# The sum over a head's sixteen scaled rows: a tree of four additions in place of one reduction

## The chip, the cores and the metric

One core of one Trainium2 chip runs the whole kernel. The metric is the device time of the execution in microseconds (us). One execution was profiled; its engines are called TensorE (PE, with its weight loads PEld), VectorE (DVE), ScalarE (ACT), GpSimd (POOL) and SyncE (SP).

## The reference, cut to what matters

Two layers on 4096 tokens of width 64, in two batches of 2048. Layer 0 is an embedding lookup, an attention with a bias and a mixture of experts; layer 1 is a relu attention and then the block in which the change lies, a memory of product keys:

```
scores, idx   = top 16 of 64 on each of two halves, for 8 heads
final_scores  = softmax(top 16 of the 16 x 16 sums of the two halves)
ind           = the 16 rows of a table of 4096 rows a head that belong to them
k = einsum('bnhk,bnhkd->bnhd', kv_scores, keys_table[ind])
v = einsum('bnhk,bnhkd->bnhd', kv_scores, values_table[ind])
out = causal softmax attention of q over k, v, per head; then @ Wo
```

So each token and head has one key and one value, each a weighted sum of 16 rows of a table. Keys and values of a row lie side by side in the input that the kernel calls `memory` (128 floats a row).

## The kernel before

The part in question is the last block of `memory`. The 4096 tokens are 32 tiles of 128 tokens (token on the partition). A tile has 8 heads, and a head of a tile is a slot; 256 slots follow one another in an order that the class `Plan` writes out once, and each engine walks the same list of steps and picks its own part. Per tile, six heads are gathered and two are dense.

- **Gathered heads.** `pool_program` on POOL issues 16 indirect DMAs a head (L1276), each of which fetches one table row for each of the 128 tokens into one sixteenth of `rowbuf[g % 3]` (three buffers, RING = 3, of 128 x 16 x 128 floats). Its row numbers lie in `row`, in SBUF. Before gather g it waits for `s_acc`, which says that the sum of gather g - 2 - 1 has been taken, so that its buffer is free. There are 192 gathers of 16 DMAs, 3072 in all; the first three are issued beside the relu attention, all others in the last block. ACT (step `scale`, L1493) multiplies each of the 16 rows by its weight from `mixw`, in place and in two halves of eight. DVE (step `mix`, L1704) then sums the 16 rows into `acc`; PE transposes the key half, ACT copies both halves out to `keys` and `vals`.
- **Dense heads.** PE spreads the weights over all 4096 rows of the head's table (L1337 to L1341), ACT takes the exponential (L1474), DVE masks it (L1697) and PE multiplies with the table (L1355), which SP streams in. No work of POOL.
- **Choosing.** DVE finds the tops, candidates and row numbers for a later tile, spread over the slots (`halves`, `candidates`, `choose`, `weigh` with `normalise`, `rows` with `find_rows`, `ranks`). `split` (L1688 to L1690) cuts the dense heads' exponents in three bf16 parts.
- **Attention.** Scores of a slot on PE (L1386), maximum on DVE (L1718), exponential on ACT (L1512), transposes (L1404) and products (L1412) on PE. Extent grows from 1 to 16 blocks over the 16 tiles of a batch and starts again with tile 16.

The sum in question is one instruction:

```
nc.vector.tensor_reduce(acc[g % AHEAD][:, :], rowbuf[g % RING][:, :, :].rearrange("p m w -> p w m"), AX.X,
                        ALU.add).then_inc(s_acc, 1)
```

It reads, for each of the 128 columns, 16 numbers that lie 128 floats apart. `link(ins)` in the diff issues an instruction of DVE and waits on DVE for its end.

Of the kernel before, what the change touches and what calls it, by code (L numbers as in the profile page):

```python
# [12 lines left out]
ALU = mybir.AluOpType  # L13
# [988 lines left out]
class Plan:  # L1002
# [6 lines left out]
    def __init__(self):  # L1009
        self.slots = [(t, hd) for t in range(TILES) for hd in self.heads(t)]  # L1010
        self.number = {at: n for n, at in enumerate(self.slots)}
        self.gathered = [at for at in self.slots if at[1] < GATHER]
# [3 lines left out]
        self.wide, self.narrow, self.part, self.unit = {}, {}, {}, {}  # L1016
        nw = nn = npart = 0
        for step in self.early + self.late:
# [3 lines left out]
            elif step[0] == "spread":  # L1022
                self.wide[step] = nw
                self.unit[step[1:]] = len(self.unit)
                nw += 1
            elif step[0] in ("similar", "turned", "query"):
                self.narrow[step] = nn
                nn += 2 if step[0] != "query" else 1
            elif step[0] in ("keys", "joined", "projected"):
                self.narrow[step] = nn  # L1030
                nn += 1
            elif step[0] == "values":
                self.narrow[step] = nn
                self.part[step] = npart
                chunks = -(-extent(self.slots[step[1]][0]) // 4)
                nn += chunks
                npart += chunks

    def heads(self, t):
        dense, rest = list(range(GATHER, HEADS)), list(range(GATHER))  # L1040
        if t < 2 or not dense:
            return rest + dense
        out = []
        for k, hd in enumerate(dense):
            out += rest[k * GATHER // DENSE:(k + 1) * GATHER // DENSE] + [hd]
        return out

    def first_dense(self, t):
        return self.number[t, GATHER] if DENSE else t * HEADS + HEADS - 1

    def choosing(self, t):
# [3 lines left out]
        if DENSE:  # L1055
            steps += [("ranks", t)]
        return steps

    def steps(self):
        beside = {n: [] for n in range(-1, len(self.slots))}  # L1060
        units = {n: [] for n in range(-1, len(self.slots))}
        closing = {n: [] for n in range(-1, len(self.slots))}
        free = free_units = 0
        for t in range(TILES):
# [3 lines left out]
            if DENSE:  # L1068
                for k in range(UNITS):
                    units[begin + k * (at - 2 - begin) // UNITS].append((t, k))  # L1070
                closing[at - 2].append(("gained", t))
                beside[begin - 1] += [("turned", t), ("split", t)]
# [21 lines left out]
        for n, (t, hd) in enumerate(self.slots):  # L1094
# [5 lines left out]
            half = (len(units[n]) + 1) // 2  # L1100
            block(units[n][:half])
# [8 lines left out]
            block(units[n][half:])  # L1110
# [10 lines left out]
        return out + [("values", n), ("head", n), ("joined", TILES - 1), ("projected", TILES - 1)]  # L1121

# [6 lines left out]
def memory(nc, A, out, c, sb, ps, sem, h, xn, xT, ident, ident16, causal, s_gathered, norm_block, relu_attention):  # L1129
# [22 lines left out]
    left = sb("left", [P, HEADS, NK], F32, c)  # L1152
# [3 lines left out]
    headi = sb("headi", [P, HEADS, TOPK], I32, c)  # L1156
    cand = sb("cand", [P, HEADS, NC], F32, c)
    candi = sb("candi", [P, HEADS, NC], U16, c)
# [8 lines left out]
    placei = sb("placei", [P, NC], I32, c)  # L1167
    placefew = sb("placefew", [P, NFEW], U16, c)
    candfew = sb("candfew", [P, HEADS, NFEW], U16, c)
    HH = GATHER // 2  # L1170
    few, many = HH * TOPK // 2 * NFEW, HH * TOPK // 2 * NC
    found = sb("found", [P, max(few + many, 2 * NK * TOPK if DENSE else 0)], U16, c)
# [4 lines left out]
    if DENSE:  # L1177
        XW = DENSE * P
        sel = sb("sel", [P, 32, P], BF16, c)
        less = sb("less", [P, DENSE, 2, NK], F32, c)  # L1180
        ranked = sb("ranked", [P, DENSE, 2, NK], F32, c)
        lessT = sb("lessT", [P, XW], F32, c)
        part = [[sb(f"part{k}{m}", [P, XW], BF16, c) for m in range(4)] for k in range(2)]
        grown = [sb(f"grown{k}", [P, CH], F32, c) for k in range(2)]
        TR = 2
        TW = DENSE * 4 * W
        tab = [xn[:, :, :].rearrange("p t d -> p (t d)")[:, k * TW:(k + 1) * TW].rearrange("p (i w) -> p i w", i=DENSE)
               for k in range(TR)]
        kd = sb("kd", [P, DENSE, D], F32, c)
        step32 = sb("step32", [P, NK, TOPK], U16, c)  # L1190
        differ = found[:, 0:2 * NK * TOPK].rearrange("p (a k r) -> p a k r", a=2, r=TOPK)
        nearest = sb("nearest", [P, 2, NK], F32, c)
        zed = sb("zed", [P, DENSE, 2, TOPK], U16, c)
        count = sb("count", [P, DENSE, TOPK], F32, c)
        chosen = sb("chosen", [P, DENSE, NC], F32, c)
        down = sb("down", [P, DENSE, TOPK], F32, c)
        downi = sb("downi", [P, DENSE, TOPK], I32, c)
# [15 lines left out]
    w3 = sb("w3", [P, 4, D], F32, c)  # L1213
# [16 lines left out]
    def numbers(pool):  # L1230
        nc.gpsimd.iota(headi[:, :, :], [[NK * NK, HEADS], [0, TOPK]], base=0, channel_multiplier=0).then_inc(s_iota, 1)
        nc.gpsimd.iota(placei[:, :], [[1, NC]], base=0, channel_multiplier=0).then_inc(s_iota, 1)
        if DENSE:
            nc.gpsimd.iota(step32[:, :, :], [[32, NK], [0, TOPK]], base=0, channel_multiplier=0).then_inc(s_iota, 1)
            nc.gpsimd.iota(downi[:, :, :], [[0, DENSE], [-1, TOPK]], base=TOPK, channel_multiplier=0).then_inc(s_iota, 1)
            nc.gpsimd.memset(sel[:, :, :], 0.0).then_inc(s_sel, 1)
            pool.wait_ge(s_sel, 1)
            lower = sel[0:NK, :, :].rearrange("k j (a b) -> k j a b", b=2)
            nc.gpsimd.affine_select(out=lower, in_=lower, compare_op=ALU.not_equal, fill=1.0, base=0,
                                    pattern=[[-1, 32], [0, NK], [-32, 2]], channel_multiplier=1).then_inc(s_sel, 1)  # L1240
            upper = sel[NK:P, :, :].rearrange("k j (a b) -> k j a b", b=2)
            nc.gpsimd.affine_select(out=upper, in_=upper, compare_op=ALU.not_equal, fill=1.0, base=0,
                                    pattern=[[0, 32], [-1, NK], [0, 2]], channel_multiplier=1).then_inc(s_sel, 1)
# [6 lines left out]
    def places(dve):  # L1250
        dve.wait_ge(s_iota, 4 if DENSE else 2)
        nc.vector.tensor_copy(headrow[:, :, :], headi[:, :, :])
        nc.vector.tensor_copy(place[:, :], placei[:, :])
        if DENSE:
            nc.vector.tensor_copy(down[:, :, :], downi[:, :, :])
# [12 lines left out]

    def pool_program(pool, turns):
        for g in turns:  # L1270
# [4 lines left out]
            for m in range(TOPK):  # L1275
                pool.indirect_dma_start(rowbuf[g % RING][:, m, :], None, A["memory"],  # L1276
                                        bass.IndirectOffsetOnAxis(ap=row[t % 2][:, hd, m:m + 1], axis=0)
                                        ).then_inc(s_gathered[g % RING], 16)

    def sync_program(sp):  # L1280
        for step, *at in plan.late:
            if step == "spread" and at[1] % UNITS_A_CHUNK == 0:
                t, k = at
                n = t * 8 + k // UNITS_A_CHUNK
                if n >= TR:
                    sp.wait_ge(s_gain, (n - TR + 1) * UNITS_A_CHUNK)
                whole = A["memory"].rearrange("(h p j) w -> p h j w", h=HEADS, p=P)
                j = n % 8 * 4
                sp.dma_start(tab[n % TR][:, :, :], whole[:, GATHER:HEADS, j:j + 4, :].rearrange("p h j w -> p h (j w)")
                             ).then_inc(s_tab[n % TR], 16)  # L1290
# [6 lines left out]
    def tensor_program(pe, steps):  # L1297
# [5 lines left out]
        for step, *at in steps:  # L1303
# [13 lines left out]
            elif step == "turned":  # L1317
                t, v = at[0], plan.narrow[here]
                pe.wait_ge(s_rank, t + 1)
                for k, frm in enumerate((less, ranked)):  # L1320
                    bank = narrow(v + k)
                    for m in range(DENSE):
# [3 lines left out]
            elif step == "spread":  # L1326
# [7 lines left out]
                b = w % 2 * 2 * CH  # L1334
                for m in range(UJ):
                    j = k * UJ + m
                    nc.tensor.matmul(S[:, b + m * XW:b + (m + 1) * XW], sel[:, j, :], rank[:, :], start=True, stop=True)  # L1337
                    to = S[:, b + CH + m * XW:b + CH + (m + 1) * XW]
                    nc.tensor.matmul(to, sel[:, j, :], hi[:, :], start=True, stop=False)  # L1339
                    nc.tensor.matmul(to, sel[:, j, :], mid[:, :], start=False, stop=False)  # L1340
                    last = nc.tensor.matmul(to, sel[:, j, :], lo[:, :], start=False, stop=True)  # L1341
                last.then_inc(s_wide, 1)
            elif step == "gain":
                t, k = at
                u = plan.unit[t, k]
                n = t * 8 + k // UNITS_A_CHUNK
                if k == 0 and t > 0:
                    pe.wait_ge(s_kd, t)
                if k % UNITS_A_CHUNK == 0:
                    pe.wait_ge(s_tab[n % TR], 16 * (n // TR + 1))  # L1350
                pe.wait_ge(s_widec, plan.wide["spread", t, k] + 1)
                for m in range(UJ):
                    j = k * UJ + m
                    for i in range(DENSE):
                        last = nc.tensor.matmul(dense[:, i * W:(i + 1) * W],  # L1355
                                                grown[u % 2][:, (m * DENSE + i) * P:(m * DENSE + i + 1) * P],
                                                tab[n % TR][:, i, j % 4 * W:(j % 4 + 1) * W],
                                                start=(j == 0 and i == 0), stop=(j == 31), skip_group_check=True)
                last.then_inc(s_gain, 1)
            elif step == "keys":  # L1360
# [3 lines left out]
                if hd < GATHER:  # L1364
# [3 lines left out]
                else:  # L1368
                    pe.wait_ge(s_kd, t + 1)
                    frm = kd[:, hd - GATHER, :]  # L1370
# [65 lines left out]
    def scalar_program(act, steps):  # L1436
        for step, *at in steps:
# [17 lines left out]
            elif step == "turned":  # L1455
                t, v = at[0], plan.narrow[here]
                hi, _, _, rank = part[t % 2]
                if t >= 2:
                    act.wait_ge(s_gain, (t - 1) * UNITS)
# [3 lines left out]
                nc.scalar.activation(hi[:, :], tp[v % 2][:, 0:XW], ACT.Copy)  # L1463
                nc.scalar.activation(lessT[:, :], tp[v % 2][:, 0:XW], ACT.Copy).then_inc(s_tpc, 1)
                act.wait_ge(s_tp, v + 2)
                nc.scalar.activation(rank[:, :], tp[(v + 1) % 2][:, 0:XW], ACT.Copy).then_inc(s_tpc, 1)
            elif step == "spread":
# [6 lines left out]
                nc.scalar.activation(grown[u % 2][:, 0:UJ * XW], S[:, b:b + UJ * XW], ACT.Exp).then_inc(s_grown, 1)  # L1474
            elif step == "gained":
                t = at[0]
                act.wait_ge(s_gain, (t + 1) * UNITS)
                act.wait_ge(s_norm, t + 1)
                for i in range(DENSE):
                    hd = GATHER + i  # L1480
# [5 lines left out]
            elif step == "scale":  # L1486
# [4 lines left out]
                for m in range(half * TOPK // 2, (half + 1) * TOPK // 2):  # L1491
                    rows = rowbuf[g % RING][:, m, :]
                    last = nc.scalar.activation(rows, rows, ACT.Copy, scale=mixw[t % 2][:, hd, m:m + 1])  # L1493
                last.then_inc(s_scaled, 1)
            elif step == "keys":
# [3 lines left out]
                if hd < GATHER:  # L1499
# [46 lines left out]
    def vector_program(dve, steps):  # L1546
# [3 lines left out]
        def halves(t, piece):  # L1550
# [9 lines left out]
            if DENSE and piece == 1:  # L1560
                m = (GATHER - 4) * 2 * NK
                last = nc.vector.tensor_tensor(less[:, :, :, :].rearrange("p i a k -> p (i a) k"),
# [254 lines left out]
```

## Time and profile before

| | |
|---|---|
| median of 3 runs | 4915.23 us (4908.36 to 4934.87) |
| profiled execution, its own time | 4902.93 us |
| its span, first to last instruction | 4901.2 us |
| mean granted TensorE clock | 0.812 |
| busy: PE, DVE, ACT, POOL | 74%, 66%, 49%, 63% |
| stretch in which POOL issues the gathers | 867.8 to 4851.2 us |

The profiled execution is 12.3 us shorter than the median of the runs. The busy share of POOL leaves out what its sequencer does between two DMAs, so an engine at 63% need not have been free for the other 37%: the idle column beside a group says how the gaps ended.

### The profile page before, as it was taken

What the parts mean: (1) busy time and instruction counts of PE and PEld (TensorE: products, weight loads), DVE (VectorE), ACT (ScalarE), POOL (GpSimd) and SP (SyncE); (2) the same over time, 40 slices, a digit from 0 to 9 for tenths busy, and PEclk for the clock granted to TensorE, in tenths of its full rate; (3) what the DMA queues carried; (4) which work ended last, traced back from release to release, by engine and by line L of the source; (5) the groups of instructions that cost most, each with busy time, mean ns of one, the idle gap of its engine ahead of it and who ended that gap; (6) DMA issues with size and microseconds to landing.
All of it is one profiled execution on the core that took longest, in us unless ns stands there. A gap on an engine that the chain in (4) does not pass through costs nothing.

```text
span 4901.2 us, 66980 instructions
## 1 busy us (share of the span) xinstructions
PE 3615.3 (74%) x20748; PEld 2718.3 (55%) x20748; DVE 3244.7 (66%) x10177; ACT 2392.2 (49%) x6337; POOL 3100.7 (63%) x3194
## 2 busy tenths in 40 slices
PE   2996443756677677888888886666677778888898
PEld 1774332545455555666666665444555556666676
DVE  3555136287776777777777777766667777777753
ACT  2443120334454455555556655444445555555665
POOL 2000223477777777777777777777777777777774
PEclk9997665877767778888889997667777888888998
DMA  3000010133343334443433333334433434333331
GB/s 35 0 0 11 31 9 5 37 93 92 88 91 87 87 87 87 87 87 87 87 83 87 85 80 91 87 88 87 87 87 87 90 84 87 87 88 87 87 88 38
DMA packets 184031, 351.74 MB, mean 72 GB/s; under 512 B 64016, under 2 KB 66704, under 8 KB 183568
## 3 DMA queue, kind: packets, MB, share of 16 engines
q0 software_dynamic: 101376, 204.68, 22.9%
q1 hardware_dynamic: 82320, 143.05, 9.4%
q8 instruction: 155, 2.54, 0.2%
q14 instruction: 180, 1.47, 0.1%
HBM read 342.19 MB, written 5.31 MB: 71 GB/s over the span
## 4 chain that ended last, share of the span: by engine, by line
POOL 34%; DVE 16%; PE 13%; issue 12%; ACT 5%; DMA 0%; POOLq 0%; ACTq 0%; DVEq 0%
POOL rowbuf L1276 34%; DVE acc L1704 4%; PE S L1386 3%; ACT rowbuf L1493 3%; PE mix L1412 3%; PE dense L1355 3%; DVE grown L1697 1%; DVE nearest L1661 1%; DVE row L1639 1%; DVE found L1630 1%; PE tp L1404 1%; DVE topi L1572 1%; DVE left L1557 1%; DVE topi L1559 1%; DVE found L1659 1%
## 5 line engine op out<-in xcount | busy, mean ns | idle before, releaser
L1276 POOL DMA_INDIRECT rowbuf<-in_memory,row x3072 | 2964.9, 965 | 1083.5 <-issue 929.1
L1493 ACT ACTIVATE rowbuf<-rowbuf,mixw 128x128 f32<-128x128 f32 x3072 | 936.3, 391 | 217.8 <-DMA rowbuf<-in_memory,row 215.9
L1386 PE MATMUL S<-keys,qt 64*128 64x512 f32 (+3 forms) x1280 | 638.1, 623 | 255.3 <-DVE grown L1697 252.7
L1704 DVE TENSOR_REDUCE acc<-rowbuf 128x128 f32<-128x2048 f32 x192 | 701.6, 3654 | 162.4 <-ACT rowbuf L1493 161.8
L1355 PE MATMUL dense<-xn,grown 128*128 128x128 f32 x4096 | 691.9, 324 | 86.2 <-DVE grown L1697 86.2
L1697 DVE SCALAR_TENSOR_TENSOR grown<-S,grown 128x512 f32<-128x512 f32 x512 | 348.5, 682 | 576.9 <-ACT grown L1474 576.4
L1412 PE MATMUL mix<-vals,probT 128*128 128x64 f32 x4352 | 617.9, 293 | 121.3 <-ACT probT L1523 120.3
L1412 PEld LDWEIGHTS mix<-vals,probT 128*128 128x128 f32 x4352 | 575.5, 208 | 189.5 <-ACT probT L1523 189.5
L1355 PEld LDWEIGHTS dense<-xn,grown 128*128 128x128 f32 x4096 | 628.0, 234 | 94.3 <-DVE grown L1697 88.9
L1337 PE MATMUL S<-part,sel 128*128 128x256 bf16 x1024 | 335.9, 328 | 319.2 <-DVE grown L1697 313.0
L1474 ACT ACTIVATE grown<-S 128x512 f32<-128x512 f32 x512 | 301.2, 588 | 524.7 <-PE S L1341 523.9
L1386 PEld LDWEIGHTS S<-keys,qt 64*128 64x128 f32 x1280 | 242.3, 212 | 544.9 <-DVE grown L1697 288.2
L1523 ACT ACTIVATE probT<-tp 128x512 f32<-128x512 f32 (+3 forms) x640 | 325.7, 532 | 201.3 <-PE tp L1404 200.2
L1404 PE MATMUL tp<-ident,prob 128*128 128x128 f32 x2176 | 378.8, 309 | 8.8 <-ACT prob L1512 4.3
L1718 DVE TENSOR_SCALAR_CACHE_REDUCE prob<-S 128x1024 f32<-128x1024 f32 (+7 forms) x256 | 252.2, 985 | 187.0 <-PE S L1386 108.4
L1404 PEld LDWEIGHTS tp<-ident,prob 128*128 128x128 f32 x2176 | 302.1, 167 | 62.7 <-issue 35.8
L1339 PE MATMUL S<-part,sel 128*128 128x256 bf16 x1024 | 335.6, 328 | 0.0
L1340 PE MATMUL S<-part,sel 128*128 128x256 bf16 x1024 | 333.7, 326 | 0.0
L1341 PE MATMUL S<-part,sel 128*128 128x256 bf16 x1024 | 331.5, 324 | 0.0
L1337 PEld LDWEIGHTS S<-part,sel 128*128 128x128 bf16 x1024 | 118.9, 116 | 352.4 <-DVE grown L1697 326.5
L1512 ACT ACTIVATE prob<-prob,nmax 128x128 f32<-128x128 f32 (+15 forms) x256 | 304.8, 1191 | 0.1
L786 POOL IOTA ranki<- 128x8 int32 x1 | 0.1, 134 | 427.2 <-POOLq L736 427.2
(298 smaller groups left out, 5074.7 us busy)
## 6 DMA issues: line engine op xcount, KB each, us to landing
xn<-in_memory SPq DMA_DIRECT2D x256, 512.0 KB
rowbuf<-in_memory,row POOLq DMA_INDIRECT x3072
slots_in<-xT SPq DMA_DIRECT2D x2, 640.0 KB, 13.9
xe<-slots_in SPq DMA_DIRECT2D x2, 640.0 KB, 4.8
slots_out<-ye SPq DMA_DIRECT2D x8, 160.0 KB, 1.8
w<-in_L_ffn_w SPq DMA_DIRECT2D x2, 512.0 KB, 6.4
out<-h SPq DMA_DIRECT2D x32, 32.0 KB
shear<-line SPq DMA_DIRECT2D x1, 576.0 KB, 22.5
```

Of the source, the lines that this page charges most:

```text
L1276: pool.indirect_dma_start(rowbuf[g % RING][:, m, :], None, A["memory"], bass.IndirectOffsetOnAxis(ap=row[t % 2][:, hd, m:m + 1], axis=0)). ...
L1337: nc.tensor.matmul(S[:, b + m * XW:b + (m + 1) * XW], sel[:, j, :], rank[:, :], start=True, stop=True)
L1339: nc.tensor.matmul(to, sel[:, j, :], hi[:, :], start=True, stop=False)
L1340: nc.tensor.matmul(to, sel[:, j, :], mid[:, :], start=False, stop=False)
L1341: last = nc.tensor.matmul(to, sel[:, j, :], lo[:, :], start=False, stop=True)
L1355: last = nc.tensor.matmul(dense[:, i * W:(i + 1) * W], grown[u % 2][:, (m * DENSE + i) * P:(m * DENSE + i + 1) * P], tab[n % TR][:, i, j % ...
L1386: last = nc.tensor.matmul(S[:, o:o + k1 - k0], q, keys[side(hd), hd // 2, k0:k1], start=True, stop=True, skip_group_check=True)
L1404: last = nc.tensor.transpose(bank[:, m % 4 * P:(m % 4 + 1) * P], prob[n % 2][:, m * P:(m + 1) * P], ident[:, :])
L1412: last = nc.tensor.matmul(O, frm[:, m % 4 * P:(m % 4 + 1) * P], vals[:, m, hd, :], start=(m == 0), stop=(m == blocks - 1))
L1493: last = nc.scalar.activation(rows, rows, ACT.Copy, scale=mixw[t % 2][:, hd, m:m + 1])
L1697: nc.vector.scalar_tensor_tensor(to, S[:, b:b + UJ * XW], TOPK + 0.5, to, ALU.is_gt, ALU.mult).then_inc(s_widec, 1)
L1704: nc.vector.tensor_reduce(acc[g % AHEAD][:, :], rowbuf[g % RING][:, :, :].rearrange("p m w -> p w m"), AX.X, ALU.add).then_inc(s_acc, 1)
```

## The change

The one reduction over 16 rows becomes four additions on DVE, each of two contiguous halves of what is left: 1024 + 1024 columns, 512 + 512, 256 + 256 in place in `rowbuf`, and 128 + 128 into `acc`. Each waits for the one ahead of it.

```
+        def add_rows(rows, to):
+            half = TOPK * W // 2
+            while half > W:
+                link(nc.vector.tensor_tensor(rows[:, 0:half], rows[:, 0:half], rows[:, half:2 * half], ALU.add))
+                half //= 2
+            nc.vector.tensor_tensor(to, rows[:, 0:W], rows[:, W:2 * W], ALU.add).then_inc(s_acc, 1)
...
             elif step == "mix":
...
-                nc.vector.tensor_reduce(acc[g % AHEAD][:, :], rowbuf[g % RING][:, :, :].rearrange("p m w -> p w m"), AX.X,
-                                        ALU.add).then_inc(s_acc, 1)
+                add_rows(rowbuf[g % RING][:, :, :].rearrange("p m w -> p (m w)"), acc[g % AHEAD][:, :])
```

The rest of the diff carries tables for another number of dense heads per tile, which is not used: `LONG` is 16 and no extent exceeds it, so `dense_heads(t)` is 2 for each tile, as before. What remains of it: `row` and `mixw` have three buffers in place of two, with the wait in `normalise` moved one tile back, and some scratch tensors (`left`, `headi`, `placei`, `downi`, the relu attention's `w3`) lie inside others that are not in use at the time.

```
-    row = [sb(f"row{k}", [P, GATHER, TOPK], U32, c) for k in range(2)]
-    mixw = [sb(f"mixw{k}", [P, HEADS, TOPK], F32, c) for k in range(2)]
+    row = [sb(f"row{k}", [P, HEADS, TOPK], U32, c) for k in range(3)]
+    mixw = [sb(f"mixw{k}", [P, HEADS, TOPK], F32, c) for k in range(3)]
...
         def normalise(t):
             dve.wait_ge(s_wexp, t + 1)
+            if t >= 3:
+                dve.wait_ge(s_scaled, 2 * plan.gathers(t - 3))
             if t >= 2:
-                dve.wait_ge(s_scaled, 2 * (t - 1) * GATHER)
-                if DENSE:
-                    dve.wait_ge(s_kd, t - 1)
+                dve.wait_ge(s_kd, t - 1)
```

On PE, ACT, POOL and SP every instruction stands where it stood. On DVE, the start of the last block (behind `split` of tile 0, the first two sums of the block) was:

```order
L1690 TENSOR_TENSOR part<-lessT,part 128x256
L1704 TENSOR_REDUCE acc<-rowbuf 128x128 x2
L1718 TENSOR_SCALAR prob,nmax<-S 128x128
L1697 SCALAR_TENSOR_TENSOR grown<-S,grown 128x512 x2
L1554 MAX top<-sims 128x8 x8
```

and is now:

```order
L1736 TENSOR_TENSOR part<-lessT,part 128x256
L1685 TENSOR_TENSOR rowbuf<-rowbuf 128x1024
L1685 TENSOR_TENSOR rowbuf<-rowbuf 128x512
L1685 TENSOR_TENSOR rowbuf<-rowbuf 128x256
L1687 TENSOR_TENSOR acc<-rowbuf 128x128
L1685 TENSOR_TENSOR rowbuf<-rowbuf 128x1024
L1685 TENSOR_TENSOR rowbuf<-rowbuf 128x512
L1685 TENSOR_TENSOR rowbuf<-rowbuf 128x256
L1687 TENSOR_TENSOR acc<-rowbuf 128x128
L1764 TENSOR_SCALAR prob,nmax<-S 128x128
```

Each reduction has become four additions in its place. Later, in a slot of the second batch, a sum with what stands around it was:

```order
L1726 RECIPROCAL rinv<-rsum 128x1
L1697 SCALAR_TENSOR_TENSOR grown<-S,grown 128x512
L1718 TENSOR_SCALAR prob,nmax<-S 128x1024
L1718 TENSOR_SCALAR prob,nmax<-S,nmax 128x768
L1704 TENSOR_REDUCE acc<-rowbuf 128x128
```

and such a slot is now:

```order
L1772 RECIPROCAL rinv<-rsum 128x1
L1744 SCALAR_TENSOR_TENSOR grown<-S,grown 128x512
L1764 TENSOR_SCALAR prob,nmax<-S 128x128
L1685 TENSOR_TENSOR rowbuf<-rowbuf 128x1024
L1685 TENSOR_TENSOR rowbuf<-rowbuf 128x512
L1685 TENSOR_TENSOR rowbuf<-rowbuf 128x256
L1687 TENSOR_TENSOR acc<-rowbuf 128x128
L1744 SCALAR_TENSOR_TENSOR grown<-S,grown 128x512
```

Nothing has moved past anything else; the slots shown differ only in their extent.

## Rows read from the trace of the kernel before

**Rows 1.** The page: the gathers' group (busy us, mean ns, idle before, its releasers) and the sums'.

```profile
L1276 POOL DMA_INDIRECT rowbuf<-in_memory,row x3072 | 2964.9, 965 | 1083.5 <-issue 929.1
L1704 DVE TENSOR_REDUCE acc<-rowbuf 128x128 f32<-128x2048 f32 x192 | 701.6, 3654 | 162.4 <-ACT rowbuf L1493 161.8
```

**Rows 2.** L1276 alone, whole trace: shortest/median/longest ns, and what ended POOL's idle time.

```profile
L1276 POOL DMA_INDIRECT rowbuf<-in_memory,row x3072: 940/944/2268, 867.8 to 4850.2; - x192
...
  issue: 929.1, 3047
  DVE acc L1704: 89.1, 23
  SPq L1757: 64.9, 1
```

**Rows 3.** L1276 again in stretches: waits in 960:1310 and 2640:2910, counts from 1310:2640 on.

```profile
  DVE acc L1704: 66.4, 5
...
L1276 POOL DMA_INDIRECT rowbuf<-in_memory,row x1047: 940/944/2092, 1309.3 to 2639.4; - x175
...
L1276 POOL DMA_INDIRECT rowbuf<-in_memory,row x201: 940/944/1906, 2639.4 to 2909.7; - x101
...
  DVE acc L1704: 20.2, 10
...
L1276 POOL DMA_INDIRECT rowbuf<-in_memory,row x1530: 940/944/2268, 2909.7 to 4850.2; - x192
```

**Rows 4.** Timeline of POOL (start us, us), at its longer waits.

```profile
1109.47 0.94 POOL L1276 DMA_INDIRECT rowbuf<-in_memory,row  x1 [12.11 <-DVE acc L1704]
...
1299.33 0.94 POOL L1276 DMA_INDIRECT rowbuf<-in_memory,row  x1 [6.03 <-DVE acc L1704]
...
2771.44 0.94 POOL L1276 DMA_INDIRECT rowbuf<-in_memory,row  x1 [6.58 <-DVE acc L1704]
...
2902.24 0.94 POOL L1276 DMA_INDIRECT rowbuf<-in_memory,row  x1 [9.26 <-DVE acc L1704]
```

**Rows 5.** Groups of DVE with shapes kept apart.

```profile
L1661 DVE TENSOR_REDUCE nearest<-found 128x128 f32<-128x2048 uint16 x64 | 146.3, 2286 | 2.2
L362 DVE TENSOR_TENSOR a0biased<-a0S,table 128x2048 f32<-128x2048 f32 x32 | 73.3, 2292 | 93.0 <-PE a0S L312 93.0
L640 DVE TENSOR_TENSOR xn<-xn,st 128x512 f32<-128x512 f32 x24 | 15.5, 688 | 0.4
L1688 DVE TENSOR_TENSOR lessT<-lessT,part 128x256 f32<-128x256 f32 x32 | 13.2, 413 | 7.6 <-ACT part L1466 6.9
L1676 DVE TENSOR_TENSOR bestd<-best 128x128 f32<-128x128 f32 x32 | 9.4, 293 | 1.1
```

**Rows 6.** Timeline of DVE (start us, us) at four instructions with two SBUF inputs.

```profile
1032.28 0.65 DVE L1630 TENSOR_TENSOR found<-spot,placefew 128x480 uint16<-128x480 uint16 x1
1032.84 1.50 DVE L1630 TENSOR_TENSOR found<-spot,place 128x1296 uint16<-128x1296 uint16 x1
...
1131.32 1.50 DVE L1630 TENSOR_TENSOR found<-spot,place 128x1296 uint16<-128x1296 uint16 x1
...
3200.35 0.40 DVE L1688 TENSOR_TENSOR lessT<-lessT,part 128x256 f32<-128x256 f32 x1
```

**Rows 7.** Timeline of POOL at the same places.

```profile
1032.51 1.23 POOL L1276 DMA_INDIRECT rowbuf<-in_memory,row  x1 [0.30 <-issue]
...
1131.92 1.71 POOL L1276 DMA_INDIRECT rowbuf<-in_memory,row  x1 [0.30 <-issue]
...
3200.37 1.21 POOL L1276 DMA_INDIRECT rowbuf<-in_memory,row  x1 [0.30 <-issue]
```

**Rows 8.** Timeline of both at one reduction.

```profile
2205.07 3.65 DVE L1704 TENSOR_REDUCE acc<-rowbuf 128x128 f32<-128x2048 f32 x1
...
2205.13 0.94 POOL L1276 DMA_INDIRECT rowbuf<-in_memory,row  x1 [0.30 <-issue]
```

**Rows 9.** All waits ahead of the first instruction of `normalise`, L1620, us and times.

```profile
  ACT beste L1454: 0.8, 2
```

More of the change, by code:

```diff
@@ L1039, in heads @@
     def heads(self, t):
-        dense, rest = list(range(GATHER, HEADS)), list(range(GATHER))
-        if t < 2 or not dense:
+        dense, rest = list(range(gather_heads(t), HEADS)), list(range(gather_heads(t)))
+        if t < 2:
             return rest + dense
@@ L1044, in heads @@
         for k, hd in enumerate(dense):
-            out += rest[k * GATHER // DENSE:(k + 1) * GATHER // DENSE] + [hd]
+            out += rest[-(-k * len(rest) // len(dense)):-(-(k + 1) * len(rest) // len(dense))] + [hd]
         return out
     def first_dense(self, t):
-        return self.number[t, GATHER] if DENSE else t * HEADS + HEADS - 1
+        return self.number[t, gather_heads(t)]
     def choosing(self, t):
@@ L1054, in choosing, with gathers, units @@
         steps += [("less", t), ("weigh", t), ("rows", t, 0), ("rows", t, 1)]
-        if DENSE:
-            steps += [("ranks", t)]
-        return steps
+        return steps + [("ranks", t)]
+    def gathers(self, t):
+        return sum(gather_heads(k) for k in range(t + 1))
+    def units(self, t):
+        return sum(units(k) for k in range(t + 1))
     def steps(self):
         beside = {n: [] for n in range(-1, len(self.slots))}
-        units = {n: [] for n in range(-1, len(self.slots))}
+        held = {n: [] for n in range(-1, len(self.slots))}
         closing = {n: [] for n in range(-1, len(self.slots))}
@@ L1067, in steps @@
             free_units = at - 2
[L1068 to L1072, printed above, removed]
+            for k in range(units(t)):
+                held[begin + k * (at - 2 - begin) // units(t)].append((t, k))
+            closing[at - 2].append(("gained", t))
+            beside[begin - 1] += [("turned", t), ("split", t)]
             if t > 0:
@@ L1099, in steps @@
             summing = []
-            half = (len(units[n]) + 1) // 2
-            block(units[n][:half])
+            half = (len(held[n]) + 1) // 2
+            block(held[n][:half])
             out += beside[n]
@@ L1109, in steps @@
                 out += [("scale", ahead, 0)]
-            block(units[n][half:])
+            block(held[n][half:])
             out += [("weights", n)]
@@ L1121, in steps, with dense_heads, gather_heads, rows_a_unit @@
         return out + [("values", n), ("head", n), ("joined", TILES - 1), ("projected", TILES - 1)]
+def dense_heads(t):
+    return DENSE if extent(t) <= LONG else DENSE - 1
+def gather_heads(t):
+    return HEADS - dense_heads(t)
+def rows_a_unit(t):
+    return CH // (dense_heads(t) * P)
+def units(t):
+    return 32 // rows_a_unit(t)
 def extent(t):
@@ new lines, in memory @@
+    TW = 8 * W
+    homes = [xn[:, :, :].rearrange("p t d -> p (t d)")[:, k * TW:(k + 1) * TW] for k in range(2)] + [
+        sb(f"tab{k}", [P, TW], F32, c)[:, :] for k in range(2, TR)]
+    kd = sb("kd", [P, DENSE, D], F32, c)
+    step32 = sb("step32", [P, NK, TOPK], U16, c)
+    left = found[:, 0:2 * HEADS * NK].bitcast(F32).rearrange("p (m k) -> p m k", k=NK)
+    differ = found[:, 0:2 * NK * TOPK].rearrange("p (a k r) -> p a k r", a=2, r=TOPK)
+    nearest = sb("nearest", [P, 2, NK], F32, c)
@@ L1638, in find_rows @@
             for hits, r, n, places, rows in parts:
-                last = nc.vector.tensor_reduce(row[t % 2][:, hs, r:r + H8], hits[:, :, :, :], AX.X, ALU.max)
+                last = nc.vector.tensor_reduce(row[t % 3][:, hs, r:r + H8], hits[:, 0:n_hs, :, :], AX.X, ALU.max)
                 link.mark(last)
@@ L1657, in ranks @@
             full = [P, 2, NK, TOPK]
-            for i in range(DENSE):
+            for i in range(nd):
                 link(nc.vector.tensor_tensor(differ[:, :, :, :], zed[:, i, :, :].unsqueeze(2).to_broadcast(full),
```

218 lines of the change are left out of this document (112 added, 106 removed).

## Prediction

> **What bounds the kernel now.** I first took the costliest groups and looked for an engine whose idle time is not idle. DVE (66% busy) and PE (74%) have gaps that end on each other. POOL looks like 63%, but of the 1083.5 us of idle time ahead of its gathers 929.1 end on "issue", that is, on nothing but its own sequencer [rows 1]. In the view of that line alone the median DMA takes 944 ns and 3047 of the 3072 gaps end on issue, 929.1 / 3047 = 0.305 us each [rows 2]. So POOL needs 1.249 us a DMA, 16 x 1.249 = 20.0 us a gathered head, and 3072 x 1.249 = 3837 us in all, of the 3983 us from 867.8 to 4851.2. Those 3983 are 2964.9 of DMAs, 929.1 of issue and 89.1 of waits for the sums (the 64.9 on SP stand ahead of the first); and of the 2964.9, (965 - 944) ns x 3072 = 65 us are DMAs longer than the median [rows 1, 2]. **POOL is the bound of the last block.** It waits for a sum only at two places [rows 3]: 66.4 us in 960:1310 and 20.2 us in 2640:2910, where the attention has its full extent. In the other 3270 us it waits 89.1 - 66.4 - 20.2 = 2.5 us [rows 2, 3]. Of the 66.4, the two waits at 1109.47 and 1299.33 make 18.1 [rows 4] and the rest is the block's start.
>
> So a faster sum on DVE can give back only what POOL waits for it, and what holds POOL up costs in full, in 3270 of 3980 us.
>
> **The sum's own time.** The reduction takes 3.654 us [rows 1]. The additions are priced by f32 rows with two inputs [rows 5]: 128 columns 0.293, 256 0.413, 512 0.688. For 1024 there is no row; from 512 to 2048 (0.688 to 2.292, one input in PSUM) a column costs 1.044 ns, so 0.688 + 512 x 1.044 = 1.22 us, and by the step from 256 to 512 (1.074 ns) 1.24. I take 1.23. The three waits between them: DVE waits for itself in the same way ahead of the L1661 reduction, 2.2 us over 64 = 0.034 us. Sum 1.23 + 0.69 + 0.41 + 0.29 + 3 x 0.034 = 2.72 us, **0.93 us less than the reduction**, 179 us less of DVE's time over 192 sums.
>
> **What the additions do to POOL.** Here the two kinds of instruction differ. I laid DVE's timeline beside POOL's and looked for the DMAs that are longer than 0.944. Under the reductions there are none: the one at 2205.07 runs for 3.65 us, and the three DMAs that start under it all take 0.94, of which the first is shown [rows 8]. Under instructions that read two tensors in SBUF there are. At 3200.35 a 256-column f32 addition runs until 3200.75; the DMA that starts at 3200.37 takes 1.21 and ends at 3201.58, 0.83 after the addition. At 1131.32 one of 1.50 us ends at 1132.82; the DMA from 1131.92 takes 1.71 and ends at 3.63 - 2.82 = 0.81 after it [rows 6, 7]. The rule these rows give: a DMA that starts while such an instruction of length L runs, t after its start, ends 0.82 after that instruction's end in place of 0.94 after its own start. The delay is L - 0.12 - t, if that is positive. DMAs start 1.249 apart, so over all phases the mean delay is (L - 0.12)^2 / (2 x 1.249): for L = 1.23 it is **0.49 us**; alone, the shorter ones would give 0.13 (0.69), 0.03 (0.41) and 0.01 (0.29).
>
> They are not alone. Between two such instructions POOL gets in: at 1032.51 a DMA starts under the 0.65 us comparison, takes 1.23, and ends at 1033.74, 0.90 after the next comparison's start and 0.60 ahead of its end [rows 6, 7]. So a DMA held by the first addition goes on at its end and ends 0.82 to 0.90 later; the next starts 0.30 after that, 1.12 to 1.20 after the first addition's end, when the second (to 0.72) and third (to 1.17, whose last 0.12 cannot hold) are over and the fourth begins only at 1.20. The short three cost next to nothing where the first has hit. I take 0.49 a sum; bounds are 0.2 (if the sums' starts, many of which come at a fixed time after a DMA's landing, fall late in POOL's period) and 0.8.
>
> The Trainium skill, "SBUF — State Buffer", Who interferes with whom, says that a DVE instruction with two SBUF inputs contends with a GpSimd instruction that reads SBUF, and that `tensor_reduce` never does on trn2; by this rule the trace agrees, with 1.21 and 0.94 us. The same section reports a probe in which `tensor_tensor` did not stall DMAs, and infers that descriptor generation needs only the write side. By that, the additions would cost POOL nothing, and only the gains of the first rival below would be left, about 4875 us.
>
> **The sum over the stretches**, in POOL's time, as POOL carries the end:
> - 960:1310. POOL's first wait ends 0.9 us earlier. The wait at 1109.47 [rows 4] is for the seventh sum of the block, in a chain through DVE: 7 x 0.93 = 6.5 us earlier. Up to the wait at 1299.33 POOL has nine heads, + 9 x 0.49 = 4.4, and the 6.0 us of that wait go: 6.5 - 4.4 + 6.0 = 8.1 us earlier (below the 16 x 0.93 = 15 that DVE could give). **-8.1.**
> - 1310:2640. 1047 / 16 = 65 heads x 0.49. **+31.9.**
> - 2640:2910. 13 heads, +6.4. From 2771.44 to 2902.24 a tile took 130.8 us, the chain of attention and sums; POOL's own pace was 1330 / 1047 x 96 = 122 [rows 3, 4]. Now the chain has six sums of 0.93 less, 125.2, and POOL six delays more, 124.9. The 20.2 us of waits go. **-13.8.**
> - 2910:4853. 1530 / 16 = 96 heads x 0.49 = 47.0, less the 2.5 us of waits in both long stretches. **+44.5.**
> - After the last DMA (50 us) one sum is in the way. **-0.9.**
>
> Together 53.6, say +53 us: 4902.9 + 53 = 4956 for an execution like the profiled one. The median of the runs lies 12.3 higher, so **4968 us**, 1.1% slower.
>
> **Edits at nothing.** `normalise`'s wait one tile back and the third buffers: ahead of its first instruction DVE idled 0.8 us in all, for ACT's exponentials [rows 9], and what POOL waited for is the sums, not row numbers [rows 2], so no wait is there to remove. If that were not so, it could only gain. Scratch tensors inside others add no wait and no instruction. ACT and PE stop waiting 0.93 us sooner for each sum; that lies under POOL's pace, except in the two stretches above. Behind the additions on DVE stand the masks that PE's dense products wait for; they come 0.93 us earlier too.
>
> **The rivals.**
> 1. Faster: POOL isn't held by these additions, since its row numbers are read at another moment or the f32 case at 3200 is something else. For it: no row shows an addition of this size and type, the f32 ones have 256 columns or fewer beside POOL. Against it: the f32 addition at 3200.35 does hold a DMA [rows 6, 7]. Gain: 0.9 + 15 (the chain's limit in 960:1310) + 20.2 + 2.5 + 0.9 = about 40 us, 4875. It decides as soon as the mean delay is below 40 / 189 = 0.21 us a sum. Chance 0.12.
> 2. No change to speak of: sums start at favourable phases, delays of 0.2 to 0.3 us. The sum waits for ACT's scaling, 161.8 us in all [rows 1], and where the scaling itself has waited for a DMA's landing, the sum comes at a fixed time in POOL's period. 0.25 x 189 = 47 less 40: about 4920. Chance 0.10.
> 3. Much slower: POOL doesn't get in between the four additions, and is held for up to 2.72 us: mean 2.72 - 0.12 - 0.6 = 2.0 us, x 189 = 378, less 40: 5250. The DMA at 1032.51 speaks against it, which got in; but its gap was between two that didn't wait for one another. Chance 0.03.
> 4. The forecast, with delays from 0.35 to 0.8 us a sum: 4940 to 5026. Chance 0.75.
>
> **The numbers.** The range has to leave out no more than 2 in 10: from 4900 (below it lies the first rival) to 5035 (above it the third). A measurement of this kernel can tell about 0.5%, 25 us, from no change: faster 0.12, same 0.10, slower 0.78.
>
> **What would show it.** DVE's busy time falls by about 179 us, and the sum's four groups read about 1.23, 0.69, 0.41 and 0.29 us. The mean of L1276's DMAs rises from 965 by 0.49 x 189 / 3072 = 30 ns, to about 995, its median stays at 944, and POOL's waits for `acc` fall from 89 to about 50, nearly all of it the first. From 1310 to 2640 it issues fewer than 1047 DMAs, about 1022. I'm wrong if the mean stays at 965 (rival 1), if it rises to 1080 (rival 3), or if POOL's waits grow again, since then something on DVE has come to be later than before.

## The result and the profile after

The changed kernel takes 4979.18 us (median of 4 runs, 4964.18 to 4989.56) against 4919.25 of the kernel before beside it: ratio 1.0117, 95% interval 1.0078 to 1.0156. The profiled execution is the fastest of the four, 4964.18 us with a span of 4962.4. The forecast was 4968, 1.1% slower.

On the page of the kernel after, the groups that answer to [rows 1] (line numbers have moved: L1276 is L1305, L1704 is L1685 and L1687):

```profile
L1305 POOL DMA_INDIRECT rowbuf<-in_memory,row x3072 | 3033.6, 987 | 1052.4 <-issue 935.0
L1527 ACT ACTIVATE rowbuf<-rowbuf,mixw 128x128 f32<-128x128 f32 x3072 | 936.4, 391 | 374.0 <-DMA rowbuf<-in_memory,row 372.3
```

The mean DMA has gone from 965 to 987 ns. ACT waits 372.3 us for DMAs to land, where it waited 215.9 before. The sum's four shapes, from the groups of DVE with shapes kept apart:

```profile
L1685 DVE TENSOR_TENSOR rowbuf<-rowbuf 128x1024 f32<-128x1024 f32 x192 | 235.3, 1226 | 173.6 <-ACT rowbuf L1527 173.1
L1685 DVE TENSOR_TENSOR rowbuf<-rowbuf 128x512 f32<-128x512 f32 x192 | 132.8, 692 | 6.6
L1685 DVE TENSOR_TENSOR rowbuf<-rowbuf 128x256 f32<-128x256 f32 x192 | 81.6, 425 | 6.5
L1687 DVE TENSOR_TENSOR acc<-rowbuf 128x128 f32<-128x128 f32 x192 | 56.7, 295 | 6.6
```

The tree does on DVE what it was priced at: 1.226 + 0.692 + 0.425 + 0.295 us and 0.034 for each wait, 2.74 against 3.65. DVE's busy time fell from 3244.7 to 3052.7 us, by 192. The kernel got slower all the same. POOL's line after, beside [rows 2], shows most of why:

```profile
L1305 POOL DMA_INDIRECT rowbuf<-in_memory,row x3072: 940/944/2207, 864.0 to 4885.7; - x192
...
  issue: 935.0, 3068
  SPq L1803: 63.3, 1
  DVE acc L1687: 53.8, 2
```

Its waits for sums fell from 89.1 to 53.8 us, in two places (46.7 at the block's start, 7.1 later); those of 2640:2910 are gone. Against these 35 us stand 68.7 us more of DMAs. The median is still 944 ns: most DMAs are untouched, some are long. One of them, timelines of DVE and then of POOL in the kernel after (the first row holds the 1024, 512 and 256 columns):

```profile
2138.80 2.41 DVE L1685 TENSOR_TENSOR rowbuf<-rowbuf 128x1024 f32<-128x1024 f32 x3 [0.35 <-ACT rowbuf L1527]
2141.25 0.29 DVE L1687 TENSOR_TENSOR acc<-rowbuf 128x128 f32<-128x128 f32 x1
```

```profile
2137.60 0.94 POOL L1305 DMA_INDIRECT rowbuf<-in_memory,row  x1 [0.30 <-issue]
2138.85 1.99 POOL L1305 DMA_INDIRECT rowbuf<-in_memory,row  x1 [0.30 <-issue]
2141.15 0.94 POOL L1305 DMA_INDIRECT rowbuf<-in_memory,row  x1 [0.30 <-issue]
```

The 1024-column addition ends at 2138.80 + 1.23 = 2140.03; the DMA that began 0.05 into it ends at 2140.84, 0.81 later. The next starts at 2141.15, past all but the last addition, and is not held. Compare the reduction of [rows 8], over three DMAs of 0.94.

In time from end to end: POOL's stretch went from 3983.4 to 4022.7 us (+39.3), the start from 867.8 to 864.0 (-3.8), and what follows POOL's last DMA from 50.0 to 75.8 (+25.8); together the 61.2 us of the two spans. The last of these, called the tail from here on, was forecast at -0.9, and the experiments come back to it.

### The profile page after: what moved, and what is told of

It is laid out like the page before. It is cut to its first block, busy times and chain, and to the rows that moved or that the text cites. A ratio compares the mean times of both kernels' runs of the same rounds, so it can differ in the third digit from the quotient of the medians.

```text
span 4962.4 us, 67556 instructions
## 1 busy us (share of the span) xinstructions
PE 3615.8 (73%) x20748; PEld 2723.5 (55%) x20748; DVE 3052.7 (62%) x10753; ACT 2390.5 (48%) x6337; POOL 3170.6 (64%) x3194
## 4 chain that ended last, share of the span: by engine, by line
POOL 52%; issue 17%; PE 7%; DVE 4%; ACT 2%; DMA 0%; POOLq 0%; ACTq 0%
POOL rowbuf L1305 52%; PE S L1418 2%; PE mix L1444 2%; PE dense L1387 1%; ACT rowbuf L1527 1%; PE tp L1436 1%; DVE grown L1744 0%; DVE row L1677 0%; DVE found L1668 0%; DVE nearest L1706 0%; DVE rowbuf L1685 0%; DVE topi L1607 0%; DVE found L1591 0%; DVE topi L1593 0%; ACT grown L1508 0%
## 5 line engine op out<-in xcount | busy, mean ns | idle before, releaser
L1305 POOL DMA_INDIRECT rowbuf<-in_memory,row x3072 | 3033.6, 987 | 1052.4 <-issue 935.0
L1527 ACT ACTIVATE rowbuf<-rowbuf,mixw 128x128 f32<-128x128 f32 x3072 | 936.4, 391 | 374.0 <-DMA rowbuf<-in_memory,row 372.3
L1418 PE MATMUL S<-keys,qt 64*128 64x512 f32 (+3 forms) x1280 | 654.5, 637 | 268.9 <-DVE grown L1744 265.4
L1387 PE MATMUL dense<-xn,grown 128*128 128x128 f32 x4096 | 678.5, 319 | 120.0 <-DVE grown L1744 119.8
L1444 PE MATMUL mix<-vals,probT 128*128 128x64 f32 x4352 | 632.8, 298 | 114.1 <-ACT probT L1557 113.1
L1444 PEld LDWEIGHTS mix<-vals,probT 128*128 128x128 f32 x4352 | 590.8, 213 | 182.1 <-ACT probT L1557 182.0
L1387 PEld LDWEIGHTS dense<-xn,grown 128*128 128x128 f32 x4096 | 615.4, 230 | 127.6 <-DVE grown L1744 122.7
L1685 DVE TENSOR_TENSOR rowbuf<-rowbuf 128x1024 f32<-128x1024 f32 (+2 forms) x576 | 449.7, 781 | 186.7 <-ACT rowbuf L1527 173.1
L1436 PE MATMUL tp<-ident,prob 128*128 128x128 f32 x2176 | 388.8, 315 | 5.6 <-ACT prob L1546 1.1
```

The lines of the kernel that those rows point to most:

```text
L1387: last = nc.tensor.matmul(dense[:, i * W:(i + 1) * W], grown[u % 2][:, (m * ND + i) * P:(m * ND + i + 1) * P], table(n)[:, i, j % (2 * UJ) ...
L1418: last = nc.tensor.matmul(S[:, o:o + k1 - k0], q, keys[side(hd), hd // 2, k0:k1], start=True, stop=True, skip_group_check=True)
L1436: last = nc.tensor.transpose(bank[:, m % 4 * P:(m % 4 + 1) * P], prob[n % 2][:, m * P:(m + 1) * P], ident[:, :])
L1444: last = nc.tensor.matmul(O, frm[:, m % 4 * P:(m % 4 + 1) * P], vals[:, m, hd, :], start=(m == 0), stop=(m == blocks - 1))
L1685: link(nc.vector.tensor_tensor(rows[:, 0:half], rows[:, 0:half], rows[:, half:2 * half], ALU.add))
```

## The experiments

The theory: POOL bounds the block; a DVE instruction of length L with two SBUF operands holds (makes longer) a DMA that starts t into it, by L - 0.12 - t; DVE's own time matters only where POOL waits for sums. Rivals: the other edits carry the loss; it is DVE work of any kind; it is what the addition writes, not its two inputs; it is the total time of such instructions and not the length of one; the tail is part of the change. Intervals are 95%, against the kernel before on the same chip.

**1 and 2. Which half of the diff.** `tree_alone` is the kernel before with `add_rows` in `mix` and nothing else; `rest_alone` is the changed kernel with

```
-                add_rows(rowbuf[g % RING][:, :, :].rearrange("p m w -> p (m w)"), acc[g % AHEAD][:, :])
+                nc.vector.tensor_reduce(acc[g % AHEAD][:, :], rowbuf[g % RING][:, :, :].rearrange("p m w -> p w m"), AX.X,
+                                        ALU.add).then_inc(s_acc, 1)
```

> The kernel before with the four additions in place of the reduction, and none of the other edits. If the additions hold POOL's DMAs, as in the forecast, this is the whole change: ratio to before about 1.012, the mean gather DMA near 987 ns as after the change, POOL's wait for sums near 54 us. If the third buffers and the shared scratch have a part in it, the ratio stays under 1.008 or the DMAs' mean differs from 987.

> The changed kernel with the one reduction put back: only the other edits are left. If they cost nothing: ratio 1.000 within 0.4%, mean DMA 965 ns, waits for sums 89 us. If they carry part of the change: over 1.004.

Measured: tree_alone 1.0119 (1.0089 to 1.0149), rest_alone 0.999 (0.9967 to 1.0014). The groups of POOL's DMAs, tree_alone and then rest_alone:

```profile
L1276 POOL DMA_INDIRECT rowbuf<-in_memory,row x3072 | 3047.4, 992 | 1056.8 <-issue 934.9 <-SPq L1763 64.9 <-DVE acc L1649 56.6
```

```profile
L1305 POOL DMA_INDIRECT rowbuf<-in_memory,row x3072 | 2968.2, 966 | 1080.7 <-issue 933.6 <-DVE acc L1751 83.5 <-SPq L1804 63.3
```

The tree alone is the whole change; the third buffers and the shared scratch are worth nothing that can be measured.

**3 and 4. Two inputs or DVE work.** Both put one instruction that nothing needs behind each sum of rest_alone, nearly equally long; `sel` is a table of constants, read here as f32, and `extra` is scratch:

```
+                other = sel[:, :, :].rearrange("p j k -> p (j k)").bitcast(F32)
+                link(nc.vector.tensor_tensor(extra[:, :], other[:, 0:1024], other[:, 1024:2048], ALU.add))
```

```
...
+                link(nc.vector.tensor_reduce(extra[:, 0:1], other[:, 0:1024], AX.X, ALU.add))
```

> The kernel rest_alone, and behind each sum one more instruction on DVE that nothing needs: a 1024-column f32 addition of two SBUF operands (constants) into a scratch tensor, 1.23 us. If two SBUF inputs hold POOL: the DMAs' mean rises by 0.3 to 0.5 us a sum, 20 to 30 ns, to 985 to 995, and the time rises by 60 to 100 us, 1.012 to 1.020, since DVE's own 1.26 us can add waits in the two places where POOL waits for sums. If DVE's own time were what counts, this and the next kernel would come out alike.

> The same, but the extra instruction behind each sum is a reduction over 1024 f32 columns of one SBUF operand, about 1.2 us of DVE. If only two inputs hold POOL: the DMAs' mean stays at 965 ns and the time rises only by what POOL waits for sums more, 10 to 40 us, 1.002 to 1.008. If any DVE work of that length does it, it is as slow as extra_two_inputs.

Measured: two inputs 1.0206 (1.0171 to 1.0242), one input 1.0121 (1.0088 to 1.0153). The extra instructions took 1.216 and 1.207 us. POOL's groups, two inputs and then one:

```profile
L1306 POOL DMA_INDIRECT rowbuf<-in_memory,row x3072 | 3042.7, 990 | 1104.3 <-issue 929.6 <-DVE acc L1752 111.4 <-SPq L1807 63.3
```

```profile
L1306 POOL DMA_INDIRECT rowbuf<-in_memory,row x3072 | 2966.5, 966 | 1142.8 <-issue 928.3 <-DVE acc L1752 149.3 <-SPq L1807 64.9
```

This separates the two costs. With one input the DMAs are as before (966 ns), and POOL's waits for sums rise from 89 to 149 us: 60 us, the whole loss. I had given that 10 to 40, too little: 1.24 us a sum lengthens DVE's part by 7.4 us a tile, and the two places where POOL waits get wider. With two inputs the DMAs carry 76 us more than with one, and the waits are 38 us shorter, since a POOL that is held has less to wait for. Of the DMAs that started while an extra instruction ran, at least 0.12 us before its end, the mean was 0.945 us over 173 with one input and 1.42 over 169 with two; the longest of the first 0.952. The ratio with two inputs lies just over the 1.012 to 1.020 expected. Under an addition of 1.21 us at 975.53, timelines of DVE and POOL with two inputs:

```profile
975.53 1.21 DVE L1755 TENSOR_TENSOR extra<-sel 128x1024 f32<-128x1024 f32 x1
```

```profile
975.58 1.98 POOL L1306 DMA_INDIRECT rowbuf<-in_memory,row  x1 [0.30 <-issue]
```

and in the kernel with one input, a reduction of 1.21 us:

```profile
1150.55 1.21 DVE L1755 TENSOR_REDUCE extra<-sel 128x1 f32<-128x1024 f32 x1
```

```profile
1150.62 0.95 POOL L1306 DMA_INDIRECT rowbuf<-in_memory,row  x1 [0.30 <-issue]
1151.88 0.94 POOL L1306 DMA_INDIRECT rowbuf<-in_memory,row  x1 [0.30 <-issue]
```

The two extra instructions differ in what they write too, 1024 columns against one, so this pair alone leaves the write as a cause. The kernel before rules it out: its maxima (L1718) read one operand, in PSUM, and write 1024 f32 columns into SBUF in 1.22 us, and the 132 DMAs that started under one of that shape, at least 0.12 us before its end, took 0.944 us in the mean and 0.947 at most. One of them, DVE and then POOL:

```profile
2011.18 1.22 DVE L1718 TENSOR_SCALAR_CACHE_REDUCE prob<-S 128x1024 f32<-128x1024 f32 x1
```

```profile
2011.27 0.94 POOL L1276 DMA_INDIRECT rowbuf<-in_memory,row  x1 [0.30 <-issue]
```

**5 and 6. The length of one instruction.** `add_rows` of the changed kernel with each level cut in pieces, PIECE = 512 or 256:

```
-                link(nc.vector.tensor_tensor(rows[:, 0:half], rows[:, 0:half], rows[:, half:2 * half], ALU.add))
+                for k in range(0, half, PIECE):
+                    n = min(PIECE, half)
+                    link.mark(nc.vector.tensor_tensor(rows[:, k:k + n], rows[:, k:k + n], rows[:, half + k:half + k + n],
+                                                      ALU.add))
+                link.wait()
```

> The changed kernel with its first addition cut in two of 512 columns each; the same sums, DVE longer by 0.2 us a head. A DMA that starts t into an instruction of length L is delayed by L - 0.12 - t, so the mean over all phases falls from 0.48 to 0.35 us a head, and from the measured 0.39 (1024-column additions alone) in proportion to 0.28. Mean DMA about 981 ns against 987; time 15 to 25 us less than after the change, ratio to before about 1.008. If what costs is the total time of two-input instructions and not the length of one, it gets slower, 1.014.

> All additions of 256 columns at most, seven and a last of 128: DVE takes about 3.4 us a head, nearly the reduction's 3.65. By the length rule the mean delay is 0.25 us a head over all phases (0.2 in proportion to what was measured): mean DMA about 977 ns, ratio to before about 1.004 to 1.006. If the total of two-input time counts: 1.02.

Measured: 1.0069 (1.005 to 1.0088) and 1.0065 (1.0044 to 1.0086), means of 982 and 978 ns:

```profile
L1306 POOL DMA_INDIRECT rowbuf<-in_memory,row x3072 | 3017.0, 982 | 1058.5 <-issue 930.0 <-DVE acc L1692 65.2 <-SPq L1808 63.0
```

```profile
L1306 POOL DMA_INDIRECT rowbuf<-in_memory,row x3072 | 3005.2, 978 | 1061.4 <-issue 931.3 <-DVE acc L1692 66.6 <-SPq L1808 63.2
```

More instructions and more two-input time in all, and yet shorter DMAs: over 2965 us, 52 and 40 us more in place of 68 to 82, 0.27 and 0.21 us for each of 189 sums, where 0.28 and 0.2 were expected. So the holds go by the length of one instruction. In time the pieces of 256 gave no more than those of 512, and missed the 1.004 to 1.006 expected; by their profiles they are worth 9 us of POOL's stretch (4012.5 and 4003.4), less than these intervals tell apart. The tails of these two profiles are long, 91 and 92 us (table below), which takes back part of what the shorter holds gave.

**7. A sum that holds nothing.** `turned`: ACT writes the scaled rows transposed into a buffer of its own, once the sum before has been taken from it, DVE reduces contiguously, and POOL's buffer is free once scaled. `row` and `mixw` go back to two buffers and `PT` to 2 to make room.

```
-                pool.wait_ge(s_acc, g - RING + 1)
+                pool.wait_ge(s_scaled, 2 * (g - RING + 1))
...
+                if g > 0:
+                    act.wait_ge(s_acc, g)
...
-                    last = nc.scalar.activation(rows, rows, ACT.Copy, scale=mixw[t % 3][:, hd, m:m + 1])
+                    last = nc.scalar.activation(turned[:, :, m], rows, ACT.Copy, scale=mixw[t % 2][:, hd, m:m + 1])
...
-                add_rows(rowbuf[g % RING][:, :, :].rearrange("p m w -> p (m w)"), acc[g % AHEAD][:, :])
+                nc.vector.tensor_reduce(acc[g % AHEAD][:, :], turned[:, :, :], AX.X, ALU.add).then_inc(s_acc, 1)
```

> A version with neither: ScalarE writes the scaled rows transposed (the sixteen of a column side by side) into a buffer of their own, and the reduction reads them contiguously; POOL's buffer is free as soon as the rows are scaled. One SBUF input, so no hold: mean DMA 965 ns; the reduction should take about 2.29 us, as the other one over 2048 contiguous f32 columns, in place of 3.65; POOL's waits for sums go but for the first. It keeps two buffers of row numbers and weights, and two of transposed weights in place of three, to make room. Expected 25 to 45 us less than before, ratio 0.991 to 0.995. If scattered writes are dear on ScalarE (391 ns a row now) or the contiguous read gains nothing, 1.00 or more.

Measured: 4900.89 us, 0.995 (0.9929 to 0.997). This one beats both kernels, at the upper end of the 0.991 to 0.995 expected. Its groups:

```profile
L1306 POOL DMA_INDIRECT rowbuf<-in_memory,row x3072 | 2961.6, 964 | 1063.9 <-issue 927.3 <-ACT turned L1530 71.2 <-SPq L1805 64.9
L1530 ACT ACTIVATE turned<-rowbuf,mixw 128x128 f32<-128x128 f32 x3072 | 977.4, 487 | 353.8 <-DMA rowbuf<-in_memory,row 349.8 <-issue 2.4
...
L1753 DVE TENSOR_REDUCE acc<-turned 128x128 f32<-128x2048 f32 x192 | 438.6, 2285 | 193.2 <-ACT turned L1530 193.2
```

The same reduction over contiguous columns takes 2.285 us, 1.37 less than the strided one and 0.46 less than the tree, with DMAs at 964 ns. The scattered writes cost ACT 41 us of busy time, which lie under POOL's pace. POOL still waits 71 us, where only the first wait was expected to stay: 44 at the block's start and 27 later. Its stretch is 3960.6 us, 24 less than the mean before. The kernel changes the layout, the moment at which a buffer is free and the number of buffers at once, and no run parts what each is worth.

**8 to 11. The tail.** Two more profiles of each kernel, unchanged, to see whether the 50.0 us behind POOL's last DMA and the 75.8 after the change are properties of the kernels.

> The kernel before, unchanged, for one more profile. What follows POOL's last DMA took 50.0 us in its first profile and 71.8 in rest_alone, against 75.8 and 80.8 in the two profiles with the tree. If the change makes this tail longer, it stays near 50 to 72 here; if TensorE's clock in the last 100 us sets it, whatever the kernel, it goes with the time at 1.2 GHz and can come out at 75 to 90 too. Stretch of POOL's DMAs: 3983 us, within 4.

> The changed kernel, unchanged, for one more profile. Its own time lies over the profiled 4964, near the median of 4979; POOL's stretch between 4023 and 4040, as the delay a sum goes with the phase at which the sums start (0.36 to 0.43 us so far); the tail by the clock, 50 to 90.

> As before_again_1: POOL's stretch 3983 us within 4, a tail that goes with the time at 1.2 GHz in the last 100 us.

> As after_again_1: POOL's stretch 4023 to 4040 us, the tail by the clock, 50 to 90.

Own times 4929.41 and 4925.02 before, 4976.26 and 4992.34 after. From the timelines and the granted clock, all thirteen profiles. A clock of 1.2 GHz is a granted clock of 0.50. The last column counts the matmuls that start after POOL's last DMA has ended, of 20748 in every profile:

| profile | span | POOL's stretch | tail | at 1.2 GHz in the last 60 us of POOL's stretch | at 1.2 GHz in the tail | matmuls left |
|---|---|---|---|---|---|---|
| before | 4901.2 | 3983.4 | 50.0 | 21 | 15 | 232 |
| before_again_1 | 4927.6 | 3984.8 | 79.2 | 32 | 79 | 268 |
| before_again_2 | 4923.3 | 3985.0 | 73.7 | 22 | 64 | 259 |
| rest_alone | 4921.7 | 3985.6 | 71.8 | 24 | 64 | 233 |
| extra_one_input | 4981.1 | 4044.4 | 71.2 | 19 | 54 | 272 |
| extra_two_inputs | 5010.6 | 4083.8 | 62.5 | 24 | 43 | 237 |
| turned | 4899.2 | 3960.6 | 71.0 | 34 | 57 | 273 |
| after (tree) | 4962.4 | 4022.7 | 75.8 | 56 | 52 | 305 |
| after_again_1 (tree) | 4974.5 | 4028.0 | 80.8 | 58 | 60 | 305 |
| after_again_2 (tree) | 4990.6 | 4034.7 | 93.2 | 58 | 93 | 305 |
| tree_alone (tree) | 4986.9 | 4039.2 | 80.8 | 58 | 60 | 305 |
| pieces_512 (tree) | 4967.1 | 4012.5 | 91.3 | 57 | 88 | 305 |
| pieces_256 (tree) | 4960.6 | 4003.4 | 92.2 | 54 | 89 | 306 |

The mean of POOL's stretch rises from 3984.7 (the first four rows) to 4031.2 (the first four rows marked tree), **46.5 us**; the four before lie within 2.2 us of one another, the four after within 16.5. The tail is 50 to 79 us without the tree and 76 to 93 with it (93.2 lies over the 50 to 90 expected), and in both it is the longer the more of it runs at 1.2 GHz. The last 60 us of POOL's work and what follows, of the kernel before's first profile, then before_again_1, then after_again_2 (columns: us, busy us and instructions of PE, PEld, DVE, ACT and POOL, granted clock, DMA share, GB/s):

```profile
4791.00:4851.00 60.00, 55.27 (x304) 41.78 (x302) 23.44 (x28) 37.05 (x94) 45.37 (x49) 0.83 0.31 54
4851.00:4901.10 50.10, 40.05 (x233) 31.22 (x233) 11.82 (x18) 24.55 (x50) 0.18 (x1) 0.85 0.01 3
```

```profile
4788.00:4848.00 60.00, 54.06 (x247) 38.40 (x246) 19.35 (x24) 34.21 (x87) 45.37 (x49) 0.74 0.30 54
4848.00:4927.50 79.50, 74.27 (x272) 57.60 (x271) 14.29 (x20) 26.70 (x54) 0.45 (x1) 0.50 0.01 2
```

```profile
4837.00:4897.00 60.00, 54.07 (x181) 38.66 (x179) 13.81 (x25) 25.23 (x62) 45.39 (x48) 0.52 0.30 54
4897.00:4990.50 93.50, 87.82 (x309) 65.96 (x308) 15.88 (x30) 35.87 (x78) 0.42 (x1) 0.50 0.01 2
```

PE is busy for 90% or more of the last 60 us of POOL's work in all three. At 0.83 it does 304 matmuls there and has 233 left; at 0.52 it does 181 and has 309 left, at half clock. So at the very end PE is the bound, not POOL, and its clock has a large part in the tail. In the first profile of before PE had run at 2.4 GHz for 133 us when the clock fell, for 20.5 us; in after_again_2 it had for 51 us, and the fall lasted 153.

The longer tail belongs to the tree. Without it PE is at 1.2 GHz for 19 to 34 of the last 60 us of POOL's stretch and has 232 to 273 matmuls left; with it, for 54 to 58 us, and has 305 or 306 left, in every one of the profiles. The mean tail is 68 us over the seven without and 86 over the six with it (69 and 83 over the four and four of the kernels themselves). The holds alone don't bring it, since extra_two_inputs has them and a tail of 62.5, and a shorter sum alone doesn't, since `turned` has one and 71.0. **What in the tree makes the clock fall earlier there stays open**, and no kernel was run that sets it.

## Why the prediction was right, point by point

- **POOL is the bound.** Right. Its stretch carries the loss, and two-input DVE work lengthens it even where nothing needs its result (extra_two_inputs).
- **The sum's own time, 2.72 us.** Measured 2.74. DVE's busy time fell by 192 us where 179 were forecast, but the 179 had the three waits in them, which aren't busy time; with them the sums are 176 us shorter.
- **The rule, L - 0.12 - t.** Right, but for a few DMAs that start together with the addition. Over the 188 additions of 1024 columns in the first profile after that have a DMA to hold, the rule with each one's own t and L gives 0.416 us in the mean, and the DMAs were 0.386 longer than 944 ns. The difference is four DMAs that started 0.016 to 0.031 us into the addition and were not held at all, where the rule gives each over 1.1 us. For every one of the other 184 the rule holds within 0.012 us.
- **The term 0.49 us a sum: over-sized, by two causes.** The DMAs' 68.2, 70.4, 75.7 and 82.0 us over 2965.4 (the mean of the four profiles without the tree) make 0.36 to 0.43 us for each of 189 sums, 0.39 in the mean. It took all phases as equally likely, but of the 188 sums, 39 had their next DMA start 1.000 to 1.125 us in, twice an equal share, where little is left to hold: with the real phases the rule gives 0.42. The DMAs that aren't held take the other 0.03. The second rival named the phases, and the term came out a fifth smaller and not by half.
- **The three short additions cost next to nothing behind the first.** Right: DMAs started inside the first as forecast, and those after it were on average not longer than 944 ns.
- **The gains: right in kind, 8 us over-sized.** POOL's waits went from 89.1 to 53.8 us, forecast about 50, and those of 2640:2910 to nothing. But a gap that no longer ends on a wait ends on issue: that rose from 929.1 to 935.0, which the sum left out.
- **What came out where, and luck.** POOL's stretch rose by 46.5 us over four profiles each, forecast 54.5 (the sum without its tail). The sum had holds for 9 + 65 + 13 + 96 = 183 sums, 89.7 us, and gains of 35.2; measured were 74.1 and 27.6. So the holds are 16 us less and the gains 8 less, with opposite signs. The rest of the 57 us by the ratio falls to the tail, +14 in the mean of those profiles, which the forecast put at -0.9. It read the tail as a fixed 50 us off one profile, and that profile was the shortest of its kind. That the total came within 11 us of the median, 4968 against 4979, is in part luck: two terms too large on opposite sides, and one missing.
- **The count of DMAs.** From 1310 to 2640 POOL issued 1032 where 1022 were forecast, after 1047 before: the same over-sized term.
- **The median 12.3 us over the profiled execution** was taken as given. By the table it is that same tail: the further profiles of before spend 24 to 29 us more there, and 2 or less in POOL's stretch.
- **Edits at nothing.** Right, by rest_alone.
- **Rival 1 (faster), 3 (much slower).** The first falls with the mean of 987 to 992 ns, the third with the same number, where it wanted 1080. The Trainium skill, "SBUF — State Buffer", Who interferes with whom, infers that `tensor_tensor` leaves descriptor generation alone; for these indirect DMAs that is not borne out. The same section's rule that two SBUF inputs contend with a GpSimd instruction that reads SBUF is borne out, by the 1.42 and 0.945 us of experiments 3 and 4.

## What to carry to other kernels

Where POOL issues indirect DMAs back to back, look at its timeline before adding a DVE instruction with two SBUF operands: the cost is not DVE's time but the holds. (L - 0.12)^2 / 2 over the 1.25 us of a DMA gave 0.49 us a sum here and 0.39 was measured, so one long instruction costs more than two halves. A reduction with one operand held none of POOL's DMAs, though POOL can still come to wait for its time, as for 60 us in experiment 4; it took 1.37 us less once its input was written contiguously. And read a tail from more than one profile before it goes into a sum.

## What the runs showed of the hardware that I had not expected

- A strided reduction (16 values 512 bytes apart, 128 columns) takes 3.65 us, the same one over contiguous values 2.285.
- The hold can fall on the other side. In the four profiles with the tree in four additions, 750 sums had a next DMA within 1.249 us of the start of their 1024-column addition. Of these DMAs, 16 that started 0 to 0.040 us into the addition took 0.94 to 0.95 us, and there the addition was the longer one: 1.256 to 1.297 us, where those with no DMA starting beside them take 1.219 to 1.227. The 665 that the rule wants held, and that were, all ended 0.812 to 0.836 us after the addition. One that was not held, DVE and then POOL in extra_two_inputs:

```profile
3987.58 1.27 DVE L1755 TENSOR_TENSOR extra<-sel 128x1024 f32<-128x1024 f32 x1
```

```profile
3987.59 0.94 POOL L1306 DMA_INDIRECT rowbuf<-in_memory,row  x1 [0.30 <-issue]
```

- Between two additions that wait for one another with a gap of 0.034 us POOL's DMA gets in, as it did between two that didn't.
- What follows POOL's last DMA differed by 29 us between two executions of the same kernel, with TensorE at 1.2 GHz for 15 or 79 us of it, while the 3983 us ahead of it agreed within 2.
